# A layer norm moved behind its projections by centred weights, and a seventh output block shared between engines

### What does this kernel compute?

```python
# layer 0: group norm, softmax attention, output projection, group norm, residual
x = group_norm(x); q, k, v = split(w_qkv @ x + b_qkv)
out = w_out @ softmax(q k^T) v + b_out
x = x + group_norm(out)
# layer 1
t = tokens(x)
h = rmsnorm(layernorm(t)) * g           # layernorm: (t - mean) / sqrt(var + 1e-5), over the channels
q, k, v = (h @ wq.T) / 8, h @ wk.T, h @ wv.T     # 8 query heads, 4 key/value heads
phi = lambda x: max(elu(x), -0.99) + 1
Q, K = phi(q), phi(k)
Y = Q * sum_s(K * v) / (Q @ sum_s(K) + 1e-6)
t = t + Y @ wo.T
y = layernorm(t) @ (sign(w - mean(w)) * mean(abs(w))) + bias
t = t + round(clip(y, -1, 1) * 7) / 7
```

### What does the change do?

The layer norm before the projections is not applied to the tokens any more. The projection weights, scaled by the norm's gain, are centred over their input channels (`wsum`, a mean by matmuls with a constant matrix, a subtraction), which removes the tokens' mean; the projections then read x1 as it is (`RAW_HI`, `RAW_LO`, `PROJ`). The tokens' reciprocal deviation `aa` is spread over the partitions by matmuls (`BCAST`), and VectorE multiplies query and key blocks by it (`CLAMP`); for values GpSimd multiplies the key block (`ka`). The transposes back, the centring and the fillers are gone. The transposes to tokens stay, for the statistics and for the residual.

```diff
-F_SHARED = 6
+F_SHARED = 7
-BK = [0, 2, 3, 4, 5, 6, 7, 1]
-TB = [1, 2, 3, 4, 5, 6, 7, 1]
+BK = [1, 2, 3, 4, 5, 0, 6, 7]
+TB = [5, 0, 6, 7]
...
# TensorE, query and key stage
+                if p == 9:
+                    pe.wait_ge(s_lo, 1)
+                    pe.wait_ge(mx_red, MX_AHEAD)
+                    for i in range(2):
+                        for s in (wsum_h, wsum_l):
+                            ins = pe.matmul(PS[:, 6 + i, :], cmean[:], s[:, half(i)], start=s is wsum_h, stop=s is wsum_l)
+                    ins.then_inc(cw_mm, 1)
...
# TensorE, layer norm and projections
+            def RAW_HI(c):
...
+                pe.wait_ge(xhi_ok, c + 1)
+                for i in range(4):
+                    os = slice((4 + i) * P, (5 + i) * P)
+                    pe.matmul(PS[:, BK[i], :], w1h[:, c, os], hTh[:, c, half(0)], start=c == 0, stop=False)
+                    pe.matmul(PS[:, BK[i], :], w1l[:, c, os], hTh[:, c, half(0)], start=False, stop=False)
...
+            def BCAST(hf):
+                bank = 7 if hf else 5
+                pe.wait_ge(t_pow, hf + 1)
+                pe.wait_ge(t1_ev, 8 if hf else 1)
+                for q in range(4):
+                    a = 4 * hf + q
+                    ins = pe.matmul(PS[:, bank, q * P:(q + 1) * P], aa[:, a:a + 1].to_broadcast([P, P]), ident[:], start=True, stop=True)
+                ins.then_inc(bc_mm, 1)
+            RAW_HI(0)
             for c in range(CT):
                 for tt in range(4):
                     T1(tt, c)
-            pe.wait_ge(g2_ab, 2)
-            warm(3, 0, wsg)
-            for c in range(2):
-                for tt in range(4, 7):
-                    T1(tt, c)
-            pe.wait_ge(t1_ev, 1)
-            warm(4, TB[0], wsg)
-            for c in range(2, CT):
-                for tt in range(4, 7):
-                    T1(tt, c)
+            RAW_LO(0)
+            RAW_HI(1)
+            RAW_HI(2)
+            BCAST(0)
+            RAW_HI(3)
+            RAW_LO(1)
+            for c in (0, 1, 2, 3):
+                for tt in range(4, 8):
+                    T1(tt, c)
+            RAW_LO(2)
+            RAW_LO(3)
...
-            to_cT(0, TB, h_d, h_a, hT_mm)
-            PROJ(0)
-            for n in range(1, 3):
-                PROJ(n)
-            pe.wait_ge(t1_ev, 8)
-            to_cT(1, TB, h_d, h_a, hT_mm)
-            for n in range(3, 13):
+            PROJ(8)
+            PROJ(9)
+            BCAST(1)
+            PROJ(10)
+            PROJ(11)
+            for n in (4, 5, 6, 7, 12):
                 PROJ(n)
...
# ScalarE: weights scaled in place; x1 rounded to its high part; the broadcast copied
+            def w1_scale(c):
...
+                affine(hTh[:, c, half(hf)], outT[:, c, half(hf)]).then_inc(xhi_ok, 1)
...
+                affine(bc[:, hf, :], PS[:, 7 if hf else 5, :]).then_inc(bc_ok, 1)
...
# GpSimd
+                        nc.gpsimd.tensor_tensor(wsum, a, w_1in[:, c, :], ALU.add).then_inc(s_sum, 1)
...
+                power(aa[:, 4 * hf:4 * hf + 4], va[:, 4 * hf:4 * hf + 4], t_pow_in, hf + 1, t_pow)
+            for i in range(4):
...
+                nc.gpsimd.tensor_tensor(ka[:, i, :], Kf[:, i % 2, half(i // 2)], bc[:, i // 2, :], ALU.mult).then_inc(ka_ok, 1)
...
-                for i in range(4 * hf, 4 * hf + 4, 2):
-                    power(az[:, i:i + 2], vz[:, i:i + 2], z_pow_in, hf + 1, z_pow)
+                power(az[:, 4 * hf:4 * hf + 4], vz[:, 4 * hf:4 * hf + 4], z_pow_in, hf + 1, z_pow)
...
# VectorE, query and key stage
+                    vec.tensor_tensor(w_1in[:, c, :], w_1in[:, c, :], PS[:, 6:8, :].rearrange("p a b -> p (a b)"), ALU.subtract).then_inc(wc_ok, 1)
...
+                    vec.tensor_tensor(w1l[:, c, :], w_1in[:, c, :], w1h[:, c, :], ALU.subtract).then_inc(w1_lo, 1)
...
# VectorE, projections
+            def CLAMP(n):
...
+                vec.tensor_tensor(U[:, x % 4, :], PS[:, BK[n % 4 if n < 8 else 4 + n % 4], :], bc[:, hf, :], ALU.mult).then_inc(raw_u, 1)
...
+                vec.tensor_scalar(eb[:, x % 2, :], U[:, x % 4, :], 0.0, WS * LN_FLOOR, ALU.min, ALU.max).then_inc(km_ok, 1)
...
-                vec.tensor_tensor_reduce(kvp, Kf[:, j, half(hf)], PS[:, BK[n % 8], :], 1.0, 0.0, ALU.mult, ALU.add,
+                vec.tensor_tensor_reduce(kvp, ka[:, i, :], PS[:, BK[n % 4], :], 1.0, 0.0, ALU.mult, ALU.add,
```

More of the change, by code:

```diff
@@ L290, in _ @@
             sp.dma_start(w_oin, w_o).then_inc(wo_in, 16)
-            sp.dma_start(R1[:], w_1).then_inc(w1_in, 16)
             ring3(0)
@@ L329, in group_var @@
                 pe.matmul(PS[:, bank, CT + a:CT + b], gmat[:], g[:, 1, a:b], start=True, stop=True).then_inc(done, 1)
[L331 to L335, removed]
             pe.wait_ge(c0_in, 32)
@@ L411, in MX @@
                     pe.wait_ge(mx_red, x)
+                if x == MX_AHEAD:
+                    pe.wait_ge(wc_ok, CT)
                 for hf in range(HF):
@@ L572, in _, with RAW_LO @@
             pe.wait_ge(cols_ok, 4)
+            pe.wait_ge(g2_pow_in, 1)
+            pe.matmul(PS[:, 0, 3:4], gmat[:], ob[:], start=True, stop=False)
             pe.wait_ge(g2_mean_in, 2)
-            pe.matmul(PS[:, 0, 3:4], gmat[:], mv2[:, 3:4, 0], start=True, stop=False)
-            pe.matmul(PS[:, 0, 3:4], gmat[:], ob[:], start=False, stop=True).then_inc(g2_mean, 1)
+            pe.matmul(PS[:, 0, 3:4], gmat[:], mv2[:, 3:4, 0], start=False, stop=True).then_inc(g2_mean, 1)
             group_var(0, gn, 3, 4, g2_var_in, 2, g2_var)
+            def RAW_HI(c):
+                if c == 0:
+                    pe.wait_ge(w1_hi, 4)
+                    pe.wait_ge(w1_lo, 4)
+                    pe.wait_ge(op_ev, 5)
+                pe.wait_ge(xhi_ok, c + 1)
[3 more added lines that the diff above has]
+                    pe.matmul(PS[:, BK[i], :], w1l[:, c, os], hTh[:, c, half(0)], start=False, stop=False)
+            def RAW_LO(c):
+                pe.wait_ge(xlo_ok, c + 1)
+                for i in range(4):
+                    os = slice((4 + i) * P, (5 + i) * P)
+                    ins = pe.matmul(PS[:, BK[i], :], w1h[:, c, os], hTl[:, c, half(0)], start=False, stop=c == CT - 1)
+                    if c == CT - 1:
+                        ins.then_inc(q1_mm, 1)
             def T1(tt, c):
-                bank, hf = TB[tt], tt // 4
+                bank, hf = TB[tt % 4], tt // 4
                 if c == 0:
[L582 to L585, removed]
-                    else:
-                        pe.wait_ge(out_n, OUT_N.index((3, bank - 6)) + 1)
+                    if tt == 0:
+                        pe.wait_ge(op_ev, 6)
+                    elif tt == 1:
+                        pe.wait_ge(g2_pow_in, 2)
+                    elif tt < 4:
+                        pe.wait_ge(out_n, OUT_N.index((3, tt - 2)) + 1)
+                    else:
+                        pe.wait_ge(t1_ev, tt - 3)
+                        if tt == 4:
+                            pe.wait_ge(bc_ok, 1)
                 if (c, hf) in X1_POOL:
@@ L629, in PROJ @@
                 o, hf = Q1[n]
[L630 to L650, removed]
-                else:
-                    for c in range(CT):
-                        ins = mm3(dst, w1h[:, c, os], w1l[:, c, os], hTh[:, c, half(hf)], hTl[:, c, half(hf)], c == 0, c == CT - 1)
+                if n == 4:
+                    pe.wait_ge(xhi_ok, 8)
+                    pe.wait_ge(xlo_ok, 8)
+                if n in (4, 5):
+                    pe.wait_ge(raw_u, n - 3)
+                elif n in (6, 7):
+                    pe.wait_ge(kv_ok, n - 5)
+                elif n < 12:
+                    pe.wait_ge(t1_ev, n - 3)
+                    if n == 11:
+                        pe.wait_ge(bc_ok, 2)
+                else:
+                    pe.wait_ge(raw_u, n - 9)
+                dst, os = PS[:, BK[n % 4 if n < 8 else 4 + n % 4], :], slice(o * P, (o + 1) * P)
+                for c in range(CT):
+                    ins = mm3(dst, w1h[:, c, os], w1l[:, c, os], hTh[:, c, half(hf)], hTl[:, c, half(hf)], c == 0, c == CT - 1)
                 ins.then_inc(q1_mm, 1)
@@ L817, in _ @@
                 qk_evac(p)
[L818 to L824, removed]
+                if p == 8:
+                    act.wait_ge(s_sum, 3)
+                    affine(wsum_h, wsum).then_inc(s_hi, 1)
+                elif 10 <= p < 14:
+                    c = p - 10
+                    act.wait_ge(wc_ok, c + 1)
+                    affine(w1h[:, c, :], w_1in[:, c, :]).then_inc(w1_hi, 1)
+                elif p >= 14 or p == 9:
+                    x_off({9: 1, 14: 2, 15: 3}[p])
             for g in range(UNITS):
@@ L830, in _ @@
                     act.wait_ge(wv_lo, 2)
+                    act.wait_ge(s_lo, 1)
+                    act.wait_ge(cw_mm, 1)
                 if g >= 3:
@@ L858, in out_norm, with x1_hi, bc_evac @@
                     affine(outT[:, c, half(hf)], outT[:, c, half(hf)], gn[:, 4, c:c + 1], bias=gn[:, 5, c:c + 1]).then_inc(out_n, 1)
+            def x1_hi(c, hf):
```

(172 more changed lines are left out.)

57 lines of the change are left out of this document (29 added, 28 removed).

### Where does the old version spend its time?

One profiled execution on the slowest core, in us unless ns is written; L12 is line 12 of the kernel. 1 busy time (PEld: TensorE's weight loads), 2 busy tenths in 40 slices (PEclk: granted clock), 3 DMA queues, 4 the chain that ended last, 5 costly groups with the idle time before them and its releaser, 6 DMA issues.

```text
span 355.1 us, 7000 instructions; the slowest of 8 cores (353.2 to 355.1 us)
## 1 busy us (share of the span) xinstructions
PE 322.8 (91%) x2947; PEld 179.8 (51%) x2947; DVE 243.3 (69%) x381; ACT 216.6 (61%) x266; POOL 194.8 (55%) x105
## 2 busy tenths in 40 slices
PE   0189999999799999999999999898899999999992
PEld 0134444444266666666666677443555445455540
DVE  1698667765766767666666597227877456898896
ACT  1190564666889999999999999034766222412271
POOL 2169955910499999999999987100510000203153
PEclk9999999999999999999999999999899999999998
DMA  7993395200003031230301010000000000000014
GB/s 163 290 339 119 74 334 126 61 0 1 0 2 90 16 79 44 48 75 18 86 9 31 5 29 2 2 0 0 2 0 3 0 1 2 0 2 0 2 77 159
DMA packets 8303, 20.34 MB, mean 57 GB/s; under 512 B 1616, under 2 KB 2000, under 8 KB 7632
## 3 DMA queue, kind: packets, MB, share of 16 engines
q1 hardware_dynamic: 8272, 19.90, 19.8%
HBM read 11.49 MB, written 2.10 MB: 38 GB/s over the span
## 4 chain that ended last, share of the span: by engine, by line
PE 69%; DVE 10%; issue 8%; POOL 7%; DMA 3%; ACT 2%; SPq 0%; POOLq 0%; DVEq 0%; ACTq 0%
PE PS L318 10%; PE PS L320 10%; PE PS L319 10%; PE PS L413 6%; PE PS L478 5%; PE PS L477 5%; POOL RP L971 4%; DMA xn<-in_xT 3%; PE PS L499 3%; PE PS L501 3%; PE PS L497 3%; PE PS L365 3%; PE PS L376 2%; POOL x_lo L971 2%; DVE mx L1093 1%
## 5 line engine op out<-in xcount | busy, mean ns | idle before, releaser
L1093 DVE TENSOR_REDUCE mx<-PS 128x1 f32<-128x1024 f32 x64 | 78.4, 1224 | 37.4 <-PE PS L413 37.4
L971 POOL TENSOR_TENSOR RP<-RP 128x1024 f16<-128x1024 f32 x29 | 61.6, 2139 | 24.4 <-ACT RP L837 24.3
L837 ACT ACTIVATE RP<-PS 128x1024 f16<-128x1024 f32 x48 | 49.0, 1020 | 0.0
L477 PE MATMUL PS<-R 128*128 128x512 f16 x128 | 48.5, 379 | 0.3 <-DVE R L1079 0.3
L478 PE MATMUL PS<-R 65*128 65x512 f16 x128 | 48.7, 380 | 0.0
L833 ACT ACTIVATE RP<-PS 128x1024 f32<-128x1024 f32 x43 | 44.1, 1026 | 5.3 <-PE PS L478 2.1
L497 PE MATMUL PS<-V,RP 128*128 128x65 f16 x384 | 40.1, 193 | 1.2 <-POOL RP L971 1.2
L499 PE MATMUL PS<-V,RP 128*128 128x64 f16 x384 | 40.2, 194 | 0.0
L501 PE MATMUL PS<-V,RP 128*128 128x65 f16 x384 | 40.1, 192 | 0.0
L413 PE MATMUL PS<-R 128*128 128x512 f16 x128 | 38.1, 379 | 1.8 <-DVE mx L1093 1.8
L497 PEld LDWEIGHTS PS<-V,RP 128*128 128x128 f16 x384 | 35.6, 96 | 7.2 <-POOL RP L971 2.0
(11 more groups left out here) (217 smaller groups left out, 780.9 us busy)
## 6 DMA issues: line engine op xcount, KB each, us to landing
R<-R SPq DMA_DIRECT2D x48, 128.0 KB, 2.4
R<-in_w SPq DMA_DIRECT2D x1, 2048.0 KB, 14.4
out<-R SPq DMA_DIRECT2D x8, 256.0 KB, 2.0
xn<-in_xT SPq DMA_DIRECT2D x3, 512.0 KB, 7.6
RP<-in_w_pairs SPq DMA_DIRECT2D x3, 512.0 KB, 13.6
RP<-in_w_v SPq DMA_DIRECT2D x1, 1024.0 KB, 13.1
R<-in_w_ffn SPq DMA_DIRECT2D x1, 1024.0 KB, 18.6
R<-in_w_out SPq DMA_DIRECT2D x1, 1024.0 KB, 19.1
```

The lines of the kernel that those rows point to most:

```text
L477: pe.matmul(dst, K1r[:, s1, kt], Q1r[:, s1, half(hf)], start=True, stop=False)
L971: nc.gpsimd.tensor_tensor(Pl[g % 4], P32[g % 3], Ph[g % 4], ALU.subtract).then_inc(plo, 1)
L1093: vec.tensor_reduce(mx[:, h % 2, tt:tt + 1], PS[:, 6:8, :], AX.XY, ALU.max).then_inc(mx_red, 1)
```

### How fast was the old version?

| what | value |
|---|---|
| median of three executions | 356.82 us |
| the profiled execution | 356.91 us |
| its span on the slowest core | 355.1 us |
| busy share of the span: TensorE (PE) | 91% |
| VectorE (DVE), ScalarE (ACT), GpSimd (POOL) | 69%, 61%, 55% |
| chain that ended last: TensorE, VectorE, GpSimd | 69%, 10%, 7% |
| VectorE busy in 310 to 315, 315 to 320, 320 to 325 us | 4.88, 4.44, 4.82 of 5 us |
| TensorE's longest waits in 240 to 350 us | 1.1 us for the group mean's input, 0.8 us for the group variance's |
| GpSimd after its last weight split, 72 us, until the first scores, 92 us | idle |

### What did the forecast say?

The prediction took TensorE to carry the chain of waits where the change acts. Its terms, -7.8 + 1.6 + 1.2 + 0.9 - 1.4 = -5.5 us, gave 351.3 us, with 8 chances in 10 between 347.8 and 354.5 us.

### What happened to the run time?

Run time stayed within half a per cent, down by 0.35%.

Three executions of the changed kernel took 355.45, 355.77 and 355.91 us, against a median of 356.87 us over six executions before: a ratio of 0.9965, 95% interval 0.9951 to 0.9978, or about 1.2 us less.

The account below looks back on a forecast made before the run.

Parts of the forecast that it names:

- 0.9 us were charged: Query and key stage: centring the weights costs TensorE four matmuls, 0.9 us.
- 1.4 us were credited: End of the kernel: the seventh output block's last steps leave VectorE, 2.0 us, of which 1.4 us is kept as gain.
- 1.2 us of stalls: Projection stage: VectorE's 12 added multiplies, some 8 us, mostly hide under TensorE; 1.2 us of stalls remain.
- the low clock: At the norm: idle time ahead stays, so the low clock falls on matmuls that count, costing 1.6 us.
- 7.8 us of transposes, centring, fillers and waits removed: From the norm through the first four projections: TensorE needs 15.3 us instead of 23.1 us, 7.8 us less.
- The rival that the prediction named: Projection stage: VectorE becomes the limit, its 8 us of multiplies appear in full; 358.5 us; slower by over 0.2%: 0.10.
- its other part: Query and key stage, in the case forecast at 358.5 us: the centring delays the first scores by 2 us.
- should hide: Query and key stage: the extra VectorE, ScalarE and GpSimd work there should hide, so nothing was charged for it.

### Why was the prediction wrong?

The main cause of the small gain is an order on VectorE. The rebuilt projection stage brought nearly all that was forecast of it, and 4.0 us of that were given back at once, because the reciprocals of the denominators stand behind the clamp of one projection's block (`CLAMP(13)`). With these two exchanged and nothing else, the kernel took 351.65 us, 4.1 us less than the changed one. That this is within 0.4 us of the forecast 351.3 us is in part luck: in that kernel the centring still cost 2.2 us where 0.9 us were charged and the last output block gave 0.8 us where 1.4 us were credited, against which the wait for the reciprocals cost 0.4 us where 1.2 us of stalls were charged, and the low clock met only some cores.

Point by point:

- The prediction had TensorE on the path through the norm, 7.8 us of transposes, centring, fillers and waits removed, and 1.6 us given back for a low clock, together 6.2 us. Measured from the output projection's first eviction to the denominators' matmuls: 58.53 us before, 50.88 us on six cores (7.65 us gained) and 52.5 us on two (6.0 us gained). The removed work held in size. The low clock held on the two cores whose clock fell; on the other six it stayed up, which the prediction did not foresee. With the idle time there filled by seven matmuls, all eight cores kept the full clock and the time fell from 351.57 to 350.2 us (both kernels had the two instructions exchanged and ScalarE's last offsets moved one step earlier).
- The prediction charged "1.2 us of stalls" for VectorE's multiplies. This is the step that failed, in its size and in its cause: against the kernel before, 4.3 us went into one hole and the stretch right behind it, and the multiplies were not the reason. The load was no issue: in 25 us of projections VectorE was busy for 23.5 us and TensorE never idle, and without the multiplies the wait ahead of the matmuls that spread the reciprocals was still 2.6 instead of 3.1 us. What was missed lies in the diff: before, VectorE did the block that was ready, then the reciprocals, then the next block; after, the next block's clamp, which needs the end of the projection that runs meanwhile, comes ahead of the reciprocals. So TensorE finished that projection and then waited for the multiply and clamp (1.1 us) and the reciprocals (1.9 us), 3.1 us where it had waited 0.3 us. The hole also cost the clock: matmuls of 0.38 us showed as 0.63 us behind it. The exchange of two lines gave back 2.4 us of waiting and 1.6 us behind it. The rival that the prediction named, VectorE as the limit of the whole stage, did not happen; its other part, first scores that come 2 us later, did (next point).
- The prediction charged 0.9 us for centring the weights and said the other engines' work "should hide". This step failed too. The four matmuls are 0.9 us; but TensorE also waited 0.6 us, until the low part of the sum was ready, and one of ScalarE's residual offsets (1.14 us) was now the last thing before the first exponential, another 0.75 us. Together 2.2 us, which the softmax stage behind it (145.9 us before, 145.8 us after) handed on. With the centring left out the stage was 1.5 us shorter; with the offsets one step earlier the first exponential came 0.76 us sooner. So 1.3 us of this term were missing.
- The prediction kept 1.4 us for the seventh output block. Alone in the kernel before it brought 0.8 us: VectorE has two steps fewer there, but GpSimd's add of 1.26 us now runs beside the eighth block and holds one VectorE step for 1.50 us, which takes 0.43 us alone. The Trainium skill, "SBUF — State Buffer", section "SBUF: two separate sides", says that VectorE and GpSimd share one pair of ports under an exclusive lock: between a GpSimd instruction and a VectorE one in a two-port mode, whichever starts first keeps the pair for its whole length and the other waits. The trace agrees in its times: the VectorE step began at 349.42 us, 0.04 us behind the add, and ended at 350.92 us, 0.28 us after the add. In which mode the step ran, no run shows.

The sum by stages on the median core is +2.2 - 7.65 + 2.8 + 1.5 - 0.8 = -1.95 us, or -1.8 us if everything from the output projection's first eviction to the end is taken in one piece (115.26 to 111.25 us); the times, which are those of the slowest core, show about -1.2 us. Two things lie between. First, a core whose clock fell at the norm took 112.9 us for that piece and so gained only 0.1 us in all; in two of the three executions the slowest core has the mean clock of 0.985 that these cores have in the profiled one. Second, the time up to the first eviction of the query and key stage, unchanged on the median core, differs from core to core: core 7, the slowest of the profiled execution, kept its clock at the norm but came to that eviction at 72.46 us, the slowest core of the kernel before at 71.61 us, which takes 0.85 us off the 1.8 us. How the two mix over all executions isn't known. No run took the changed kernel's centring wait of 0.6 us away by itself, so that share is read from the trace only.

The Trainium skill, "Perfetto Trace Analysis", section "Optimization Strategy", advises to find the gaps on the engine that limits and to trace which semaphore each waits for and which instruction raises it. The trace agrees that this leads to the cause: TensorE's gap of 3.1 us ends with the reciprocals, these stand behind the clamp, and the clamp waits for the projection. The same chain can be read from the new order in the diff.

### What carries over to other kernels?

Where an engine's instructions are reordered, write down for every small result that another engine waits for which instruction stands just ahead of it in its own queue and what that one waits for; a queue that runs in order turns a clamp waiting for TensorE into a stall of TensorE. A higher load on an engine that keeps up costs little (8 us of multiplies lengthened the stage by 0.5 us here), while one misplaced instruction cost 4 us. Look also at what comes last before a long stage starts: a side job of 1.14 us on ScalarE in that place cost 0.75 us.

### What did the runs show of the hardware?

- The same idle time on TensorE ahead of the first projection matmuls, where it waits for the group norm's mean and variance (0.9 and 0.8 us, close together), was followed by a clock at the lower level on some cores and not on others, in one execution of one kernel: on cores 0 and 4 in the changed kernel, on cores 0, 2 and 5 with the reciprocals moved ahead of the clamp, on five cores without the centring. It cost such a core 1.5 to 1.7 us, and filling the idle time with seven matmuls kept all eight at the full level. The Trainium skill, "TensorE: Matmul & The Clock Gate", section "What's actually happening", says that the monitor behind the clock runs freely, not in step with the kernel, so that the same kernel meets it in different phases; cores that differ in one execution agree with that.
- A wait of 3.1 us on TensorE was dear twice: with it cut to 0.7 us by the exchange of two instructions, the stage became 4.0 us shorter, 2.4 us of waiting and 1.6 us behind it. Waits of 0.3 and 0.7 us in the same place left the clock at 1.00. Behind a wait of 2.6 us (the kernel without the multiplies) it fell on core 0 (0.66 in the 5 us stretch there) and stayed at 1.00 on core 1, whose clock had fallen at the norm 45 us earlier.
